# A macaron block on one core: products of zeros ahead of the first step, loads in another order, and a new order of steps

## The chip, the cores and the metric

The kernel runs on one NeuronCore of one Trainium2 chip. The time is device time in microseconds (us) of one execution. Three runs of the kernel before gave 276.05 us in the median (275.83 to 277.79). In the text TensorE is PE, VectorE is DVE, ScalarE is ACT, GpSimd is POOL, and SP is the engine that issues most of the loads.

## The reference, cut to what matters

`x` is (4, 256, 256) in float32. The first 256 tokens of `x` (batch 0) also pass through a mixture-of-experts FFN before and after the attention.

```
x = x + 0.5 * ffn(layernorm(x), topk_idx, topk_weight, gate_w, up_w, down_w)
x = x + attn(layernorm(x), Wqkv, Wo, q_norm_w, k_norm_w, w0, w1, w2, lr_w, lr_b, ...)
x = x + 0.5 * ffn(layernorm(x), ...)

attn: q, k, v = split(x @ Wqkv.T)
      windowed attention, 16 heads of 16: softmax(rope(rms(q)) @ rope(rms(k)).T, causal, window 128) @ v
      fast weights, 4 heads of 64, chunks of 128 tokens: gradients of (w0, w1, w2) from silu(k), silu(v)
          with learned rates, w updated, then applied to silu(q), and rms-normed
      out = (attention + fast weights) @ Wo.T
ffn:  16 experts, inner size 176, 4 of them per token, as one dense product of inner size 2816
      whose hidden units are scaled by the token's expert weights
```

## The kernel before, in words

The work is cut into eight tiles of 128 tokens (`ORDER`: batch and half, starting with both halves of batch 1) and four FFN passes of 128 tokens (the two token tiles of batch 0, before and after the attention). An FFN pass has 11 units; unit `i` uses one slice (768 KB) of the weights `wff`, which stay in SBUF after their first load.

Each engine works through a list of steps written out by hand in `STEPS` (lines 80 to 107). `number` gives each letter its index, so the n-th `P2` in a list is tile n. Nothing chooses an order at run time: an engine that comes to a step waits there on semaphores, and all later steps in its list wait behind it. All products are in float32; one product of the program is two records of matmul in the profile (a transpose is one). The letters on PE are:

- `C`: two transposes of the expert coefficients (L808). `G1`: transposes of the layernormed FFN input (L815).
- `F`: one gate and up unit, 16 records (L832). `D`: one down unit, 4 records (L843).
- `P1`: transposes of the layernormed tile (L853). `P2`: the projections (L865 with 512 columns, L867 with 268). `P4`, `PR`, `P3`: transposes of v, of the rotated q and k, of the normalised q and k.
- `S`, `T`, `V`: scores, transposes of the probabilities, and the product with v, four units a tile (L908 or L915, L926, L938). `Ta`, `Tb`, `Tc1`, `Tc2`: the products of the fast weights (L979 and L982, L993, L1011, L1017). `O1`, `O2`, `O3`: transposes and output projection (L950, L955, L962).
- `S`, `V`, `Ta` and `Tb` use parts of the array: their operands lie on 32 or 64 rows, or their results on 32 or 64 columns. They are called tiled steps here.

On the other engines a step has the same letter as the one on PE that it feeds or drains. `G` and `L` are the statistics of a layernorm on DVE and its power on POOL. POOL's `Q` is two operations on 128x512 (L414, L415), its `F` scales the hidden units for `D` (L400). ACT's `T` copies the transposed probabilities of tiles with half 0 (L555); for half 1 DVE does it with two masked products (L727, L729). ACT's `P2` is a run of nine operations (L490 to L505), and DVE's `P2` then makes silu (L664, L665), which POOL's `Q` and PE's `P4` wait for.

Loads are issued by SP in the order of the code from line 331 on. Two are issued by ACT:

```
act.dma_start(consts[:], consts_d).then_inc(l_consts, 16)
act.dma_start(xs[:, 1], x_d[1]...).then_inc(l_x[1], 16)
```

PE's `P2` of tile 0 waits for `wqkv`, `F` of unit i in pass 0 for its own slice, and DVE's first `L` steps for `xs[:, 1]`.

Of the kernel before, what the change touches and what calls it, by code (L numbers as in the profile page):

```python
# [42 lines left out]
P = 128  # L43
B, S, D = 4, 256, 256
H, HD = 16, 16
NH, FD = 4, 64
E, I, TOPK = 16, 176, 4
# [4 lines left out]
NEARLY = 2 * D + FD + 3 * NH  # L52
# [26 lines left out]

STEPS = {  # L80
    "pe": """
        C G1 P1 P2 F F F D D F P4 D F F PR F D P3 S P1 F P2 S D D F T S Ta V P4 F T S D D V PR F D T S V G1
        Tb D D Tc1 T S P3 Tc2 V F P1 T P2 O1 S V O2 F T O3 Ta P4 V F S D D T PR F V S Tb F Tc1 D T P3 Tc2 F
        P1 V S P2 O1 T F D O2 Ta S D F V O3 T S D P4 F V PR D T F V Tb F Tc1 D D Tc2 T S P3 V D O1 D T O2 S
        O3 P1 V P2 T S Ta G1 F P4 V S T F Tb F D Tc1 V PR F Tc2 S P3 T F V P1 S O1 P2 T S Ta D D F V D O2 F
        T O3 F Tb D V D T S P4 Tc1 V F Tc2 PR D T P3 S P1 V P2 O1 S F T Ta O2 D D F O3 S V D P4 T Tb G1 S F
        PR V Tc1 T D P3 S V Tc2 P1 T F V P2 O1 T S F S Ta O2 V D T O3 V F S P4 T D PR F S V F Tb S D T Tc1 F
        Tc2 V S T P3 F O1 Ta V D D O2 S T O3 D V Tb T F V Tc1 T F V Tc2 D D O1 F D O2 D O3 D""",
    "act": """
        G1 CX P1 P2 F F F Q N F F P4 PR F F P3 P1 F P2 S F T Q Ta S V N F P4 E T S V PR F T S G1 S V Tc1 T  # L90
        Tc2 V P3 P1 S F P2 O2 V F Ta Q S P4 N V F S PR F F V Tc1 P3 Tc2 P1 F V S P2 F T Ta Q O2 S F V E N S
        T P4 F V PR T F F V Tc1 S Tc2 T P3 V S O2 T P1 V S P2 G1 Ta T F S V N Q F F T P4 Tc1 V PR F S Tc2 P3
        T S F P1 V S P2 Ta F E S O2 V F F V Q N P4 V Tc1 S Tc2 PR P3 P1 F V S P2 F S Ta Q O2 V N F S P4 G1
        PR V F Tc1 S P3 V Tc2 P1 F V S P2 T E F S O2 V Ta Q T S V F P4 PR T F N S S V F T Tc1 S F Tc2 V P3
        Ta F S V O2 V S F V Tc1 F V Tc2 F O2""",
    "dve": """
        C G G1 L L P1 P1 R P2 F F F N G F F N2 F F F S S Z P2 G1 F S Ta F K S F N S Tb FE N2 Tc1 L Tc2 P1 S
        Tc3 L F T O1 S P2 T O3 F Ta F S T N F P1 Tb N2 F Tc1 T Tc2 S Tc3 S F O1 Z P2 F Ta S O3 F K F S N F
        Tb N2 Tc1 F Tc2 S Tc3 O1 FE L O3 P1 G S L S G1 L P2 Ta F P1 N F L Tb F S Tc1 N2 F S Tc2 Tc3 S O1 F T
        Z S Ta F K F T P2 P1 O3 F Tb T N S Tc1 Tc2 N2 T Tc3 S F O1 S P2 F Ta T O3 G S F G1 N Tb T S N2 T P1  # L100
        Tc1 F Tc2 T Tc3 S FE F O1 Z S P2 F S Ta O3 F S K F S N Tb F S Tc1 N2 F Tc2 S Tc3 T O1 Ta T F S O3 T
        Tb F T Tc1 F Tc2 Tc3 O1 F O3 FE""",
    "pool": """
        R G L L P2 F F Q F NR N F F F G P2 F F Q NR F Ta F F N L Tc2 F L P2 Q F NR Ta N F F Tc2 F F P2 Q F
        NR Ta F N F F F Tc2 L G L Q P2 Ta F NR N F F L L Tc2 P2 F F Ta F F Q NR N Tc2 F F P2 Q F Ta G NR N F
        Tc2 P2 F F Q NR F Ta N F F F Tc2 Ta F F Tc2 F F F""",
}


# [18 lines left out]

LATE = (4,)
EARLY = 6  # L130

KV_FREE = [max([m + 1 for m in range(n) if KV_SLOT[ORDER[m][0]] == KV_SLOT[ORDER[n][0]] and ORDER[m][0] != ORDER[n][0]],
               default=0) for n in range(NT)]
# [5 lines left out]
def build(nc, x_d, wff_d, wqkv_d, wo_d, w02_d, w1_d, par_d, consts_d, mask_d, out_d):  # L139
    ctx = ExitStack()  # L140
    with ctx:
        def sb(name, shape, dt=F32):
            return ctx.enter_context(nc.sbuf_tensor(name, shape, dt))
# [4 lines left out]
        def sem(name):  # L148
            return ctx.enter_context(nc.semaphore(name))
# [3 lines left out]
        wqkv = sb("wqkv", [P, DK, 3 * D + 3 * NH])  # L153
        wo = sb("wo", [P, DK, D])
        par = sb("par", [P, NPAR])
# [16 lines left out]
        xs = sb("xs", [P, B, 2, D])  # L172
        coef1 = sb("coef1", [P, 2, TOPK, E])
        coef = sb("coef", [P, 2, E])
        coef_e = sb("coef_e", [P, 2, E, P // E])
        coefx = sb("coefx", [P, 2 * P])

        fst = sb("fst", [P, 2, 6])
        fmv = sb("fmv", [P, 2, 2])
# [70 lines left out]
        DN = bank("DN")  # L250
# [13 lines left out]
        l_x = [sem(f"l_x{b}") for b in range(B)]  # L264
        l_consts, l_norm, l_par, l_mask = (sem(n) for n in ("l_consts", "l_norm", "l_par", "l_mask"))
        l_wqkv, l_wo, l_init = (sem(n) for n in ("l_wqkv", "l_wo", "l_init"))
        l_wff = [sem(f"l_wff{i}") for i in range(FT // 2)]
        stored = sem("stored")

        zeroed, ones_ready, trig_ready = sem("zeroed"), sem("ones_ready"), sem("trig_ready")  # L270
        coef_ready, coefx_psum, coefx_ready = (sem(n) for n in ("coef_ready", "coefx_psum", "coefx_ready"))

# [26 lines left out]
        def gate_up(m):  # L299

            return SC[:, (m % 3 - 1) * 512:(m % 3) * 512] if m < EARLY and m % 3 else GU[:]

# [26 lines left out]
        @block.sync  # L329
        def _(sp):  # L330
            sp.dma_start(xs[:, 0], x_d[0].rearrange("(t p) d -> p t d", p=P)).then_inc(l_x[0], 16)
            sp.dma_start(wff[:, 0:2, :], wff_d[:, 0:2, :]).then_inc(l_wff[0], 16)
            sp.dma_start(par[:, 0:NEARLY], par_d[0:NEARLY].partition_broadcast(P)).then_inc(l_norm, 16)
            sp.dma_start(wqkv[:], wqkv_d).then_inc(l_wqkv, 16)
            sp.dma_start(par[:, NEARLY:], par_d[NEARLY:].partition_broadcast(P)).then_inc(l_par, 16)
            for i in range(1, FT // 2):
                sp.dma_start(wff[:, 2 * i:2 * i + 2, :], wff_d[:, 2 * i:2 * i + 2, :]).then_inc(l_wff[i], 16)
                if i == 3:
                    sp.wait_ge(zeroed, 3)
                    for h in range(NH):  # L340
                        p, a = h // 2, h % 2
                        rows = slice(FD * a, FD * a + FD)
                        sp.dma_start(w02[rows, INIT, p, :, FD * a:FD * a + FD], w02_d[h]).then_inc(l_init, 16)
                        sp.dma_start(w1oh[rows, INIT, p, FD * a:FD * a + FD], w1_d[h, 0]).then_inc(l_init, 16)
                        sp.dma_start(w1ho[rows, INIT, p, FD * a:FD * a + FD], w1_d[h, 1]).then_inc(l_init, 16)
                if i == 2:
                    sp.dma_start(mask[:], mask_d).then_inc(l_mask, 16)
                    sp.dma_start(wo[:], wo_d).then_inc(l_wo, 16)
                    for b in (2, 3):
                        sp.dma_start(xs[:, b], x_d[b].rearrange("(t p) d -> p t d", p=P)).then_inc(l_x[b], 16)  # L350
            for n, (b, t) in enumerate(ORDER):
                if b:
                    sp.wait_ge(x2_ready, n + 1)
                    sp.dma_start(out_d[b, t * P:(t + 1) * P, :], xs[:, b, t]).then_inc(stored, 16)
            for t in range(2):
                sp.wait_ge(ffn_added, 3 + t)
                sp.dma_start(out_d[0, t * P:(t + 1) * P, :], xs[:, 0, t]).then_inc(stored, 16)
            sp.wait_ge(stored, 16 * 2 * B)
# [93 lines left out]
        def _(act):  # L452
# [5 lines left out]
                act.wait_ge(act_chain, links[0])  # L458

            act.dma_start(consts[:], consts_d).then_inc(l_consts, 16)  # L460
            act.dma_start(xs[:, 1], x_d[1].rearrange("(t p) d -> p t d", p=P)).then_inc(l_x[1], 16)
            for step in SCHEDULE["act"]:
                kind, n = step[0], step[1] if len(step) > 1 else 0
                if kind == "CX":
# [74 lines left out]
                elif kind == "S":  # L539
                    q, t = n * NUNIT + step[2], ORDER[n][1]  # L540
# [38 lines left out]
        def _(dve):  # L579
            links = [0]  # L580

            def link(ins):
                links[0] += 1
                ins.then_inc(dve_chain, 1)
                dve.wait_ge(dve_chain, links[0])

            for step in SCHEDULE["dve"]:
                kind, n = step[0], step[1] if len(step) > 1 else 0
                if kind == "C":
# [33 lines left out]
                elif kind == "G":  # L623
                    t = n % 2
# [5 lines left out]
                elif kind == "G1":  # L630
                    t = n % 2
# [68 lines left out]
                elif kind == "S":  # L700
                    q, t = n * NUNIT + step[2], ORDER[n][1]
# [38 lines left out]
                elif kind == "O3":  # L740
                    b, t = ORDER[n]
# [15 lines left out]
                elif kind == "Tb":  # L757
                    old, new, t = w_old(n), KV_SLOT[ORDER[n][0]], ORDER[n][1]
# [36 lines left out]
        def _(pe):  # L795
            def wait_all(*pairs):
                for s, v in pairs:
                    pe.wait_ge(s, v)

            pe.wait_ge(l_consts, 16)  # L800
            for step in SCHEDULE["pe"]:
                kind, n = step[0], step[1] if len(step) > 1 else 0
# [14 lines left out]
                elif kind == "F":  # L817

                    i, t = step[2], n % 2
# [3 lines left out]
                    if n == 0:  # L823
                        pe.wait_ge(l_wff[i], 16)
                    if m > EARLY:
                        pe.wait_ge(gated, m)
# [9 lines left out]
                elif kind == "D":  # L836
                    i = step[2]
# [4 lines left out]
                    for a in range(2):  # L842
                        mm = pe.matmul(DN[:, 0:D], fh[:, m % 3, a * P:(a + 1) * P], wff[:, 2 * i + a, 2 * D:3 * D],  # L843
                                       start=(i == 0 and a == 0), stop=(i == NU - 1 and a == 1))
# [10 lines left out]
                elif kind == "P2":  # L855
# [10 lines left out]
                    for k in range(DK):  # L866
                        mm = pe.matmul(Y[:, 0:D + 3 * NH], xnT[:, k], wqkv[:, k, 512:], start=(k == 0),  # L867
                                       stop=(k == DK - 1))
# [23 lines left out]
                elif kind == "S":  # L892
# [71 lines left out]
                elif kind == "Ta":  # L964
# [11 lines left out]
                    for p in range(NPAIR):  # L976
# [95 lines left out]
```

## Time and profile before

| | us |
|---|---|
| median of three runs | 276.05 |
| the profiled execution, whole | 276.66 |
| its span, first to last instruction | 274.9 |
| PE busy | 258.3 (94%) |
| DVE busy | 206.2 (75%) |
| POOL busy | 145.6 (53%) |
| ACT busy | 134.5 (49%) |

The span is counted from the first instruction. Busy time is the union of an engine's records; matmuls are pipelined, so the records of neighbours overlap, and the price of a step on PE is better read as the distance from its first record to the first record of the next step.

### The profile page before, as it was taken

To read this page: it belongs to the slowest core of one execution; us is meant where nothing else is said; L and a number is where in the kernel's file an instruction comes from. 1 tells how busy PE (TensorE), PEld (TensorE's weight loads), DVE (VectorE), ACT (ScalarE), POOL (GpSimd) and SP (SyncE) were. 2 spreads that over 40 slices of the span, in tenths; PEclk is the share of its full clock that TensorE was granted. 3 is DMA by queue.
4 is the path that set the end of the run, shared out by engine and by line. 5 is a ranking of instruction groups with operands and counts; after the bars stand their busy time and mean duration, and the time that the engine had idled before them with its cause. 6 is when DMAs were issued, how large, how long until landed. Compare 5 with 4: busy or idle time off the path is not lost.

```text
span 274.9 us, 6742 instructions
## 1 busy us (share of the span) xinstructions
PE 258.3 (94%) x2474; PEld 212.7 (77%) x2474; DVE 206.2 (75%) x607; ACT 134.5 (49%) x406; POOL 145.6 (53%) x206
## 2 busy tenths in 40 slices
PE   0499999999999999998989999999999999999996
PEld 0278978877779888896578878786968788798894
DVE  2635548988897868676588798977999787798963
ACT  1143328755553558444664763256545585553321
POOL 6217927773497239632289521992783177721331
PEclk9999999999999999999999999999999999999999
DMA  7999900000000000000000000000000000000001
GB/s 231 383 372 376 409 10 4 0 4 2 0 23 0 2 1 21 1 4 0 0 2 2 1 4 0 23 0 2 2 1 2 1 2 19 2 4 0 21 2 57
DMA packets 5936, 13.69 MB, mean 50 GB/s; under 512 B 1680, under 2 KB 3856, under 8 KB 5904
## 3 DMA queue, kind: packets, MB, share of 16 engines
q1 hardware_dynamic: 5488, 12.90, 12.7%
q8 instruction: 20, 0.33, 0.5%
q10 hardware_dynamic: 416, 0.37, 0.5%
q14 instruction: 12, 0.10, 0.1%
HBM read 12.22 MB, written 1.05 MB: 48 GB/s over the span
## 4 chain that ended last, share of the span: by engine, by line
PE 82%; DVE 4%; issue 2%; ACT 2%; POOL 0%; DVEq 0%; ACTq 0%
PE GU L832 25%; PE DN L843 13%; PE XY L865 5%; PE PT L926 5%; PE PT L938 5%; PE SC L915 4%; PE SC L908 4%; PE XY L1011 3%; PE XY L867 2%; PE TR L962 2%; PE XY L993 2%; PE XY L979 2%; PE TR L874 2%; PE XY L1017 1%; PE TR L950 1%
## 5 line engine op out<-in xcount | busy, mean ns | idle before, releaser
L832 PE MATMUL GU<-fxT,wff 128*128 128x128 f32 x640 | 79.4, 277 | 0.8 <-ACT fxT L471 0.5
L832 PEld LDWEIGHTS GU<-fxT,wff 128*128 128x128 f32 x640 | 75.2, 192 | 4.0 <-DVE fb L644 1.2
L843 PE MATMUL DN<-wff,fh 128*128 128x256 f32 x176 | 45.3, 389 | 0.3 <-POOL fh L400 0.2
L400 POOL TENSOR_TENSOR fh<-fb,coefx 128x256 f32<-128x256 f32 x44 | 33.5, 770 | 18.1 <-DVE fb L644 17.8
L843 PEld LDWEIGHTS DN<-wff,fh 128*128 128x128 f32 x176 | 30.9, 190 | 6.0 <-issue 1.7
L477 ACT ACTIVATE fth<-GU 128x256 f32<-128x256 f32 x40 | 15.4, 384 | 38.0 <-PE GU L832 37.8
L643 DVE SCALAR_TENSOR_TENSOR fb<-fth,GU 128x256 f32<-128x256 f32 x40 | 16.6, 416 | 10.2 <-ACT fth L477 9.9
L547 ACT ACTIVATE pS<-SC,nmax 128x128 f32<-128x128 f32 x64 | 18.2, 371 | 6.8 <-DVE nmax L721 6.7
L547 ACT ACTIVATE pS<-pS,nmax 128x128 f32<-128x128 f32 x64 | 20.3, 391 | 1.1 <-DVE nmax L711 0.9
L926 PE MATMUL PT<-consts,pS 128*128 128x128 f32 x128 | 19.4, 274 | 0.7 <-ACT oS L561 0.7
L405 POOL TENSOR_SCALAR msqk<-ssqk 128x2 f32<-128x2 f32 x8 | 1.6, 198 | 32.9 <-ACT s L500 32.8
L865 PE MATMUL XY<-wqkv,xnT 128*128 128x512 f32 x32 | 17.5, 672 | 0.6 <-ACT xnT L482 0.5
L711 DVE CUSTOM_DVE_ANT_0 pS<-SC,mask 128x128 f32<-128x128 f32 x64 | 14.7, 285 | 4.4 <-PE SC L908 4.4
L644 DVE TENSOR_TENSOR fb<-fb,GU 128x256 f32<-128x256 f32 x40 | 16.8, 420 | 1.4
L926 PEld LDWEIGHTS PT<-consts,pS 128*128 128x128 f32 x128 | 15.1, 141 | 2.7 <-ACT pS L547 0.8
L440 POOL TENSOR_TENSOR dd<-dg,lr 128x128 f32<-128x128 f32 x16 | 6.5, 409 | 20.0 <-issue 10.9
L938 PE MATMUL PT<-pT,vS 128*32 128x128 f32 x384 | 17.1, 281 | 0.0
L561 ACT ACTIVATE oS<-PT 128x128 f32<-128x128 f32 x32 | 8.9, 278 | 13.6 <-PE PT L938 13.6
L448 POOL TENSOR_SCALAR ms<-ss 128x4 f32<-128x4 f32 x8 | 1.6, 204 | 25.6 <-DVE ss L785 25.6
L414 POOL TENSOR_TENSOR rp<-s,par 128x512 f32<-128x512 f32 x8 | 10.3, 1291 | 8.0 <-DVE s2v L665 8.0
L915 PE MATMUL SC<-kT,qTm 32*64 32x192 f32 (+1 forms) x256 | 14.3, 337 | 0.0
L418 POOL TENSOR_TENSOR nrm<-ss,halfc 128x8 f32<-128x8 f32 x8 | 13.2, 1644 | 1.6 <-DVE ss L673 1.6
(150 smaller groups left out, 554.7 us busy)
## 6 DMA issues: line engine op xcount, KB each, us to landing
wff<-wff_dram SPq DMA_DIRECT2D x11, 768.0 KB, 10.5
out<-xs SPq DMA_DIRECT2D x8, 128.0 KB, 1.7
wqkv<-wqkv_dram SPq DMA_DIRECT2D x1, 780.0 KB, 8.1
xs<-x_dram SPq DMA_DIRECT2D x3, 256.0 KB, 12.4
par<-par_dram SPq DMA_DIRECT2D x1, 512.0 KB, 8.9
par<-par_dram SPq DMA_DIRECT2D x1, 294.0 KB, 6.6
xs<-x_dram ACTq DMA_DIRECT2D x1, 256.0 KB, 7.3
mask<-mask_dram SPq DMA_DIRECT2D x1, 256.0 KB, 12.1
```

What stands on the lines that cost most here:

```text
L400: pool.tensor_tensor(heads(fh[:, m % 3], 2, P), heads(fb[:, m % 2], 2, P), coefx[:, t * P:(t + 1) * P].unsqueeze(1).broadcast_to([P, 2, P] ...
L477: act.activation(fth[:, m % 2], gate_up(m)[:, 0:D], ACT.Tanh, scale=0.5).then_inc(fth_ready, 1)
L547: last = act.activation(e, e if t == 0 else SC[:, at:at + P], ACT.Exp, scale=-1.0, bias=nmax[:, q % 2, a:a + 1])
L643: link(dve.scalar_tensor_tensor(fb[:, s], fth[:, s], 1.0, gate_up(m)[:, 0:D], ALU.add, ALU.mult))
L644: dve.tensor_tensor(fb[:, s], fb[:, s], gate_up(m)[:, D:2 * D], ALU.mult).then_inc(gated, 1)
L711: last = dve.tensor_tensor_reduce(pS[:, q % 2, a * P:(a + 1) * P], SC[:, at:at + P], add_mask, 1.0, -MASKED, ALU.add, ALU.min, nmax[:, q % ...
L832: mm = pe.matmul(gate_up(m)[:, (2 * g + a) * P:(2 * g + a + 1) * P], wff[:, 2 * i + a, (2 * g + k) * P:(2 * g + k + 1) * P], fxT[:, t, k * ...
L843: mm = pe.matmul(DN[:, 0:D], fh[:, m % 3, a * P:(a + 1) * P], wff[:, 2 * i + a, 2 * D:3 * D], start=(i == 0 and a == 0), stop=(i == NU - 1 ...
L865: pe.matmul(X, xnT[:, k], wqkv[:, k, 0:512], start=(k == 0), stop=(k == DK - 1))
L915: mm = pe.matmul(SC[q_cols, at + k_cols.start:at + k_cols.stop], qTm[rows, s, a % 2, c, q_cols], kT[rows, KV_SLOT[b], c, k_cols], start=Tr ...
L926: mm = pe.transpose(PT[:, j * P:(j + 1) * P], pS[:, q % 2, j * P:(j + 1) * P], ident)
L938: mm = pe.matmul(PT[32 * a:32 * a + 32, 0:P], vS[:, KV_SLOT[b], k, HU * u + a], pT[:, q % 2, k, a * P:(a + 1) * P], start=(k == 0), stop=( ...
```

## The change

PE starts with 11 products of a 128x128 tile of zeros with itself into the bank `DN`. That tile is written by DVE as its first instruction; PE waits for it. SP loads both halves of `x` and the projection weights ahead of the first FFN slice, and the second block of parameters moves behind slice 1; ACT no longer issues the load of `xs[:, 1]`. PE's list begins with `P1 G1 P2 C` instead of `C G1 P1 P2`, and all four lists have a new order with the same steps in them.

```diff
@@ STEPS @@
     "pe": """
-        C G1 P1 P2 F F F D D F P4 D F F PR F D P3 S P1 F P2 S D D F T S Ta V P4 F T S D D V PR F D T S V G1
-        Tb D D Tc1 T S P3 Tc2 V F P1 T P2 O1 S V O2 F T O3 Ta P4 V F S D D T PR F V S Tb F Tc1 D T P3 Tc2 F
-        P1 V S P2 O1 T F D O2 Ta S D F V O3 T S D P4 F V PR D T F V Tb F Tc1 D D Tc2 T S P3 V D O1 D T O2 S
-        O3 P1 V P2 T S Ta G1 F P4 V S T F Tb F D Tc1 V PR F Tc2 S P3 T F V P1 S O1 P2 T S Ta D D F V D O2 F
-        T O3 F Tb D V D T S P4 Tc1 V F Tc2 PR D T P3 S P1 V P2 O1 S F T Ta O2 D D F O3 S V D P4 T Tb G1 S F
-        PR V Tc1 T D P3 S V Tc2 P1 T F V P2 O1 T S F S Ta O2 V D T O3 V F S P4 T D PR F S V F Tb S D T Tc1 F
-        Tc2 V S T P3 F O1 Ta V D D O2 S T O3 D V Tb T F V Tc1 T F V Tc2 D D O1 F D O2 D O3 D""",
+        P1 G1 P2 C F F F P4 D D D F F PR D F F P3 S P1 F P2 D F S Ta T D P4 F D V S T D F V S PR T D V Tb D
+        D G1 Tc1 S T P3 Tc2 V F P1 T P2 O1 S Ta O2 F V S T O3 F D P4 Tb V S T F V Tc1 D PR F T S Tc2 P3 D P1
+        V S O1 P2 S T O2 F Ta S V F D O3 T F D D F P4 V Tb T D V Tc1 PR F Tc2 T S V F P3 D D O1 D D O2 S T
+        O3 S P1 V P2 G1 S T Ta V F T P4 V F T V PR F Tb S F Tc1 D P3 T F P1 Tc2 V S F O1 P2 T S F Ta O2 V D
+        D O3 T D D S Tb F P4 Tc1 V F T D Tc2 V PR F P3 S P1 O1 P2 T S Ta O2 F S V O3 D T P4 D Tb S V Tc1 D
+        PR T G1 S V Tc2 T P3 F P1 S V P2 O1 T S F Ta V S O2 D D T O3 V D T Tb F V P4 Tc1 F D D F PR Tc2 T S
+        V P3 F O1 S Ta D T F D D V S T F O2 Tb V S T Tc1 F D V Tc2 O3 T F V D O1 F O2 D O3 D D""",
...
     "act": """
-        G1 CX P1 P2 F F F Q N F F P4 PR F F P3 P1 F P2 S F T Q Ta S V N F P4 E T S V PR F T S G1 S V Tc1 T
+        P1 G1 P2 CX Q F F P4 F F N PR F F F P3 P1 F P2 F S E Ta T Q F S V P4 T S F V N T PR S Tc1 G1 V T P3
...
     "dve": """
-        C G G1 L L P1 P1 R P2 F F F N G F F N2 F F F S S Z P2 G1 F S Ta F K S F N S Tb FE N2 Tc1 L Tc2 P1 S
+        G L L P1 G1 C R P2 F F F F N G P1 N2 F F F F S G1 Z P2 F S Ta F K S F N S Tb FE N2 L Tc1 S P1 Tc2
...
     "pool": """
-        R G L L P2 F F Q F NR N F F F G P2 F F Q NR F Ta F F N L Tc2 F L P2 Q F NR Ta N F F Tc2 F F P2 Q F
+        R G L L P2 Q F F F NR F N G F F F P2 F Q NR F Ta F F N L Tc2 P2 L F Ta Q F F NR F N Tc2 P2 Q F F Ta
...
@@ engine SP @@
             sp.dma_start(xs[:, 0], x_d[0].rearrange("(t p) d -> p t d", p=P)).then_inc(l_x[0], 16)
+            sp.dma_start(xs[:, 1], x_d[1].rearrange("(t p) d -> p t d", p=P)).then_inc(l_x[1], 16)
+            sp.dma_start(wqkv[:], wqkv_d).then_inc(l_wqkv, 16)
             sp.dma_start(wff[:, 0:2, :], wff_d[:, 0:2, :]).then_inc(l_wff[0], 16)
             sp.dma_start(par[:, 0:NEARLY], par_d[0:NEARLY].partition_broadcast(P)).then_inc(l_norm, 16)
-            sp.dma_start(wqkv[:], wqkv_d).then_inc(l_wqkv, 16)
-            sp.dma_start(par[:, NEARLY:], par_d[NEARLY:].partition_broadcast(P)).then_inc(l_par, 16)
             for i in range(1, FT // 2):
                 sp.dma_start(wff[:, 2 * i:2 * i + 2, :], wff_d[:, 2 * i:2 * i + 2, :]).then_inc(l_wff[i], 16)
+                if i == 1:
+                    sp.dma_start(par[:, NEARLY:], par_d[NEARLY:].partition_broadcast(P)).then_inc(l_par, 16)
@@ engine ACT @@
-            act.dma_start(xs[:, 1], x_d[1].rearrange("(t p) d -> p t d", p=P)).then_inc(l_x[1], 16)
@@ engine DVE @@
+            dve.memset(warm[:], 0.0).then_inc(warm_ready, 1)
             for step in SCHEDULE["dve"]:
@@ engine PE @@
+            pe.wait_ge(warm_ready, 1)
+            for _ in range(WARM):
+                pe.matmul(DN[:, 0:P], warm[:], warm[:], start=True, stop=True)
             pe.wait_ge(l_consts, 16)
```

`WARM` is 11, and `warm` is a new tile of 128x128 in SBUF.

## Rows read from the trace of the kernel before

**Rows 1.** The page: busy time by engine, and the granted clock in 40 slices.

```profile
PE 258.3 (94%) x2474; PEld 212.7 (77%) x2474; DVE 206.2 (75%) x607; ACT 134.5 (49%) x406; POOL 145.6 (53%) x206
PEclk9999999999999999999999999999999999999999
```

**Rows 2.** Busy by stretch: us, length, then PE, PEld, DVE, ACT, POOL, clock, DMA, GB/s.

```profile
130.00:146.00 16.00, 13.58 (x136) 10.35 (x137) 11.02 (x41) 9.39 (x28) 8.84 (x15) 1.00 0.00 1
146.00:272.00 126.00, 124.93 (x1288) 103.54 (x1286) 104.32 (x281) 62.44 (x193) 65.13 (x89) 1.00 0.02 5
```

**Rows 3.** Timeline of the start: start us, us, engine, line, operation, count, idle before.

```profile
8.52 0.43 DVE L621 BATCH_NORM_STATS2 lst<-xs 128x6 f32<-128x256 f32 x1 [1.14 <-DMA xs<-x_dram]
...
11.80 3.78 PE L865 MATMUL XY<-wqkv,xnT 128*128 128x512 f32 x4 [0.47 <-ACT xnT L482]
...
17.08 1.95 PE L832 MATMUL GU<-fxT,wff 128*128 128x128 f32 x16
```

**Rows 4.** Groups by shape up to 17 us: the transposes of tile 0.

```profile
L853 PE MATMUL TR<-consts,xn 128*128 128x128 f32 x2 | 0.7, 446 | 2.5 <-DVE xn L654 2.5
```

**Rows 5.** Timeline of PE: the projections of tile 1 and the step behind them.

```profile
37.95 1.88 PE L865 MATMUL XY<-wqkv,xnT 128*128 128x512 f32 x4
...
40.66 0.71 PE L908 MATMUL SC<-kT,qTm 32*128 32x128 f32 x8
```

**Rows 6.** DMA issues by time of issue (0.7, 1.2, 3.6, 19.0 us): KB each, us to landing.

```profile
xs<-x_dram SPq DMA_DIRECT2D x1, 256.0 KB, 3.5
...
wff<-wff_dram SPq DMA_DIRECT2D x1, 768.0 KB, 5.3
xs<-x_dram ACTq DMA_DIRECT2D x1, 256.0 KB, 7.3
...
wff<-wff_dram SPq DMA_DIRECT2D x1, 768.0 KB, 11.9
...
wff<-wff_dram SPq DMA_DIRECT2D x1, 768.0 KB, 4.9
```

**Rows 7.** Timeline from silu of tile 0 to POOL's `Q`.

```profile
20.77 0.42 DVE L665 SCALAR_TENSOR_TENSOR s2v<-th,vS 128x256 f32<-128x256 f32 x1
...
22.06 1.51 POOL L400 TENSOR_TENSOR fh<-fb,coefx 128x256 f32<-128x256 f32 x2 [1.69 <-DVE fb L644]
...
22.84 1.99 PE L843 MATMUL DN<-wff,fh 128*128 128x256 f32 x8 [0.23 <-POOL fh L400]
...
23.53 1.27 POOL L414 TENSOR_TENSOR rp<-s,par 128x512 f32<-128x512 f32 x1
...
24.88 1.27 POOL L415 TENSOR_TENSOR par<-rp,par 128x512 f32<-128x512 f32 x1
```

**Rows 8.** Timeline of PE: transposes ahead of a tiled step, and of one that isn't.

```profile
49.55 0.60 PE L926 MATMUL PT<-consts,pS 128*128 128x128 f32 x4
50.08 0.71 PE L908 MATMUL SC<-kT,qTm 32*128 32x128 f32 x8
...
74.51 0.60 PE L926 MATMUL PT<-consts,pS 128*128 128x128 f32 x4
74.95 1.03 PE L962 MATMUL TR<-wo,yT 128*128 128x256 f32 x4
```

**Rows 9.** Groups: the copies between `T` and `V`.

```profile
L727 DVE TENSOR_TENSOR pT<-PT,mask 128x512 f32<-128x512 f32 x16 | 11.0, 688 | 3.5 <-PE PT L926 3.4
...
L555 ACT ACTIVATE pT<-PT 128x512 f32<-128x512 f32 x16 | 9.5, 593 | 4.0 <-PE PT L926 3.7
```

**Rows 10.** Timeline of the middle: where PE waits, and a copy that comes late.

```profile
130.68 0.44 PE L853 MATMUL TR<-consts,xn 128*128 128x128 f32 x2 [0.84 <-DVE xn L654]
...
134.31 0.60 PE L926 MATMUL PT<-consts,pS 128*128 128x128 f32 x4
...
137.94 0.60 ACT L555 ACTIVATE pT<-PT 128x512 f32<-128x512 f32 x1
...
141.77 0.63 PE L926 MATMUL PT<-consts,pS 128*128 128x128 f32 x4 [0.67 <-ACT oS L561]
```

More of the change, by code:

```diff
@@ L87 @@
-        PR V Tc1 T D P3 S V Tc2 P1 T F V P2 O1 T S F S Ta O2 V D T O3 V F S P4 T D PR F S V F Tb S D T Tc1 F
-        Tc2 V S T P3 F O1 Ta V D D O2 S T O3 D V Tb T F V Tc1 T F V Tc2 D D O1 F D O2 D O3 D""",
-    "act": """
-        G1 CX P1 P2 F F F Q N F F P4 PR F F P3 P1 F P2 S F T Q Ta S V N F P4 E T S V PR F T S G1 S V Tc1 T
[L91 to L95, printed above, removed]
@@ L96 @@
-    "dve": """
-        C G G1 L L P1 P1 R P2 F F F N G F F N2 F F F S S Z P2 G1 F S Ta F K S F N S Tb FE N2 Tc1 L Tc2 P1 S
[L98 to L102, printed above, removed]
+        P1 G1 P2 C F F F P4 D D D F F PR D F F P3 S P1 F P2 D F S Ta T D P4 F D V S T D F V S PR T D V Tb D
@@ new lines @@
+        V P3 F O1 S Ta D T F D D V S T F O2 Tb V S T Tc1 F D V Tc2 O3 T F V D O1 F O2 D O3 D D""",
+    "act": """
+        P1 G1 P2 CX Q F F P4 F F N PR F F F P3 P1 F P2 F S E Ta T Q F S V P4 T S F V N T PR S Tc1 G1 V T P3
+        Tc2 S V P1 F P2 Ta O2 S F V F Q S V P4 N F V S Tc1 PR Tc2 P3 P1 V S F S P2 O2 F T Ta F V Q E T S F F
+        V T P4 S N Tc1 PR V F Tc2 T V S F P3 O2 T P1 V S S P2 T G1 Q Ta V F T P4 V S F T N PR F F V S Tc1 P3
+        F P1 Tc2 F S V P2 E Ta O2 V S F Q F P4 Tc1 N S V F V Tc2 PR F P3 P1 S P2 Ta O2 S V N Q S P4 V F Tc1
+        S PR V G1 Tc2 P3 P1 V F S P2 E T S Ta O2 V S F T V T F S Q V P4 N Tc1 F F PR T Tc2 P3 V S F Ta F S V
+        F S V Tc1 F O2 S Tc2 V F V F O2""",
@@ new lines @@
+    "dve": """
+        G L L P1 G1 C R P2 F F F F N G P1 N2 F F F F S G1 Z P2 F S Ta F S K F S N Tb FE N2 L Tc1 S P1 Tc2
+        Tc3 T F L O1 S Ta F P2 O3 S T F Tb T S F N P1 Tc1 N2 T Tc2 S Tc3 S F O1 S Z P2 F Ta F K F S O3 Tb F
+        Tc1 N F Tc2 N2 S Tc3 F O1 FE L S P1 O3 G L L S G1 P1 S P2 F Ta F L N F Tb S N2 F Tc1 T P1 F Tc2 S
+        Tc3 F O1 T Z S K Ta T F O3 P2 Tb S F N Tc1 T F N2 Tc2 Tc3 S O1 F T S P2 Ta O3 S T G Tb S F N G1 T
+        Tc1 N2 S P1 Tc2 T Tc3 S F O1 Z S K Ta FE F O3 P2 S Tb F F Tc1 N F N2 Tc2 S Tc3 O1 F S T Ta F S T Tb
+        F T Tc1 S F Tc2 O3 T Tc3 F O1 F O3 FE""",
@@ L103 @@
     "pool": """
-        R G L L P2 F F Q F NR N F F F G P2 F F Q NR F Ta F F N L Tc2 F L P2 Q F NR Ta N F F Tc2 F F P2 Q F
-        NR Ta F N F F F Tc2 L G L Q P2 Ta F NR N F F L L Tc2 P2 F F Ta F F Q NR N Tc2 F F P2 Q F Ta G NR N F
-        Tc2 P2 F F Q NR F Ta N F F F Tc2 Ta F F Tc2 F F F""",
+        R G L L P2 Q F F F NR F N G F F F P2 F Q NR F Ta F F N L Tc2 P2 L F Ta Q F F NR F N Tc2 P2 Q F F Ta
+        F NR F F N Tc2 F F L L L G P2 Q NR Ta F N F F Tc2 F F P2 Ta F F Q NR N Tc2 L F F P2 Q Ta NR G N Tc2
@@ L107 @@
+        F F F Ta P2 Q F F NR N Tc2 F F F Ta F Tc2 F F F F""",
 }
@@ L130 @@
 EARLY = 6
+WARM = 11
 KV_FREE = [max([m + 1 for m in range(n) if KV_SLOT[ORDER[m][0]] == KV_SLOT[ORDER[n][0]] and ORDER[m][0] != ORDER[n][0]],
@@ L176, in build @@
         coefx = sb("coefx", [P, 2 * P])
+        warm = sb("warm", [P, P])
         fst = sb("fst", [P, 2, 6])
@@ L268, in build @@
         stored = sem("stored")
+        warm_ready = sem("warm_ready")
         zeroed, ones_ready, trig_ready = sem("zeroed"), sem("ones_ready"), sem("trig_ready")
```

## The prediction

> **What bounds the kernel now.** I read the shares first: PE is busy for 94% of the span, the next engine for 75% [rows 1]. Then the stretches, to see whether the 94% is even: from 146 to 272 us PE works 124.9 of 126 us, while from 130 to 146 us it is idle for 2.4 of 16 [rows 2]. So the middle and the end are bound by PE's work, with one thin place, and what is left is the start. The timeline of the start shows the first projections at 11.80 us, behind DVE's statistics of batch 1, which wait for the load of `xs[:, 1]` until 8.52 [rows 3]. Since PE is dense from there on, a microsecond taken from the start moves the end by a microsecond, unless something else comes late.
>
> A second thing is hidden in those rows. The first projections take 17.08 - 11.80 = 5.28 us [rows 3], those of tile 1 take 40.66 - 37.95 = 2.71 us [rows 5]. It is the same work; the page's line of the granted clock shows its top digit in every slice [rows 1], but by the durations the first ran at the lower level (1.2 GHz) and the second at the upper (2.4 GHz). PE had been nearly idle before the first.
>
> The sum is made against the profiled execution, 276.66 us, whose span is 274.9. It lies 0.6 above the median of 276.05; I take the difference over to the median unchanged.
>
> **The start: 3.5 us.** `xs[:, 0]` lands 0.72 + 3.5 = 4.2 us, while `xs[:, 1]`, issued at 1.2, takes 7.3 because it shares the engines with slice 0 [rows 6]. In the change it goes second on SP. 256 KB at slice 0's rate (768 KB, landed by 1.2 + 5.3 = 6.5, so at most 2.3 us behind `xs[:, 0]`) [rows 6] are some 0.75 us: it lands at 4.9. From there to the first projections it is 11.80 - 8.52 = 3.28 us of statistics, power, normalising, transposes and a copy [rows 3], which gives 8.2; POOL takes the layernorm of the FFN first, so 8.3. Upper bound: `xs[:, 1]` lands only when slice 0 did, 6.5, and the projections start at 9.8. Lower bound 8.1. Before, they started at 11.8: gain 3.5 (2.0 to 3.7). The projection weights, 780 KB behind `xs[:, 1]`, need 2.3 us more at that rate, 7.2, and are hidden by this chain; if they took another 1.1 us, they would show.
>
> **The zeros.** 11 products are 22 records. Two transposes at the lower level take 0.7 us with 446 ns for the last [rows 4], so one record follows another by 0.25 us: 22 x 0.25 = 5.5 us. PE can start when DVE has written the tile, about 0.95 us by my estimate, and is through at 6.4. The transposes of tile 0 are wanted at 7.0 (1.2 us ahead of the projections), so the zeros cost nothing; their cover is 0.6 us. If the clock rises under them they end earlier. What they buy is the clock: if it is up at 8.3, the projections take 2.71 in place of 5.28, a gain of 2.57. No row shows zeros on PE, so the value lies between 0 and 2.57. I take 2.57, the nearer end: behind the projections, the first dense work on PE, the FFN units already ran at the upper level, 1.95 us for 16 records [rows 3], and the zeros are dense work too. Against it, some 2 us with only four transposes lie between the zeros and the projections. The Trainium skill, "TensorE: Matmul & The Clock Gate", says in Part 1 that the clock rises after sustained work and falls again in an idle stretch, and in Part 4 that a transpose doesn't count as busy in the same way; by that the zeros do raise it, but the gap may lose it again. The sum would then be without the 2.57; that is the first rival.
>
> **C behind the projections: -0.25.** Two transposes that lay in idle time now stand on the path.
>
> **Slices: -0.7 and -1.0.** Slice 2 landed at 3.6 + 11.9 = 15.5 [rows 6], behind the same bytes as after the change, so it stays there. The first unit starts at 8.3 + 2.7 + 0.25 = 11.25, the third is due two units of 1.79 (16 records of 0.112) later at 14.8: a wait of 0.7 that wasn't there when the units started at 17.08. Slice 4 landed at 19.0 + 4.9 = 23.9 [rows 6]. PE comes to it at 22.9 (below), a wait of 1.0; one load more on SP may add 0.5. Later slices come every 1.9 us, and units with their down steps take 2.7.
>
> **The first down unit: -0.8.** POOL's list now has `Q` ahead of the first `F`, so its two operations of 1.27 (23.53 to 26.15, 2.6 us) [rows 7] stand ahead of the scaling that `D` waits for. Silu was ready at 21.2, 4.1 us behind the projections [rows 3, 7]; after the change at 11.0 + 4.1 = 15.1, `Q` until 17.7, the first scaling (1.51 for two) until 18.5. PE is through with three units and `P4` at 17.55: a wait of 1.0, where it was 0.23 [rows 7]. Three down units of 0.87, then one FFN unit, bring PE to slice 4 at 22.9.
>
> **The order: +0.2.** A `T` step takes 0.53 ahead of a tiled step and 0.44 ahead of another [rows 8]; `F` and `D` ahead of tiled steps show the same 0.09. Counted in the lists, 60 tiled steps follow one that isn't before, 50 after: +0.9. Against it stands the distance between a unit's `T` and its `V`. `V` needs the copy between: one of 0.59 on ACT or two of 0.69 on DVE [rows 9], with ends and hand-overs 0.9 and 1.65 us. Before, only one unit of 32 has less work between them, by 0.1. In the new list six do: unit 3 of tile 3 has nothing between (0.9), units 2 and 3 of others lack 0.6, 0.7, 0.25, 0.25 and 0.1: -2.8. And the thin middle gains: the transposes of tile 4 waited 0.84 there directly behind an output projection, a `T` step 0.67 for ACT [rows 10], the layernormed FFN input takes most of the rest; the new list puts a tiled step or more ahead of each: +2.1 of the 2.4 idle [rows 2]. Together 0.9 - 2.8 + 2.1 = +0.2. Bounds: -2 (the gains don't come) to +3 (DVE's and ACT's order makes the short distances free).
>
> **Sum.** 3.5 + 2.57 - 0.25 - 0.7 - 1.0 - 0.8 + 0.2 = 3.5 us. 276.05 - 3.5 = 272.5 us; the profiled execution would be 273.1. Its own range, from the bounds: 270.3 to 274.8.
>
> **Rivals.** *The clock isn't up at 8.3.* Then the projections end at 13.6, `C` takes 0.5, no slice is waited for, and the first down unit waits 1.35 in place of 0.23: 3.5 - 0.5 - 1.1 + 0.2 = 2.1, so 274.0 us. For it speaks the gap, against it that the zeros leave no gap among themselves. 25%.
>
> *The copies queue: slower.* The price of 0.9 or 1.65 holds only if ACT or DVE is free at once. At 134.31 PE transposed and the copy came at 137.94 [rows 10], 3.6 us later, since ACT was in its run of nine operations behind the projections; there enough other work stood between `T` and `V`. With the six short distances that would be up to 2.7 us more each. From two and a third hits on the time is above 278.8; three make 280.6. Against it: the lists were moved together, and only two of the six lie near projections. 7%.
>
> *The lead is lost on the way.* The distance from an FFN unit to the next and chains through the weights' update could hold PE so that it arrives in the middle when it did before; the early 3.3 us would go, leaving 276 (275.3 to 277). The dense rows [rows 2] speak against it. 9%.
>
> *The lists are denser than I count.* Overlap hides short waits: a `T` step is shown as 0.60 us busy where the next can start after 0.44 [rows 8], so up to 0.16 us at each of 285 steps shows nowhere as idle. If the new order takes 3 us of that, 269.5 us. For it: ten tiled steps fewer behind others; against: the six short distances. 9%.
>
> **The numbers.** What remains, 50%, is the forecast. Within 1% is 273.3 to 278.8, about what a measurement can tell. Faster: three quarters of the forecast's cases, a third of the clock rival's, all of the denser lists', 0.55. Slower: 0.07. Same: 0.38. The range leaves out the queueing copies, half of the lost lead and the lowest tail: 269.6 to 275.6.
>
> **What would show it.** The first projections start at 8.3, and last 2.7 (clock up) or 5.3 us. The zeros' 22 records end by 6.4. The third FFN unit starts at 15.5, the first down unit at 18.5, the fifth FFN unit at 23.9; PE's idle rows name the slices and POOL. From 130 to 146 us PE is idle for less, and the `V` rows of tiles 3 and 5 wait for the copies. It is wrong if PE's zeros run past 7.0, if the waits of `V` are longer than 1.7, or if the lead at the fifth unit isn't there at 146.

## The result: 0.7% faster, half of what was forecast

With 20 executions of each the changed kernel takes 274.28 us in the median (273.92 to 276.06), the kernel before 276.61 us (274.74 to 277.79); the ratio is 0.9933 (95%: 0.9917 to 0.9948), a gain of 1.9 us (the two medians alone differ by 2.3). Forecast were 3.5 us and 272.5 us, with a range of 269.6 to 275.6 and 0.55 for a gain of over 1%. The time lies in the range, on the gain the forecast was wrong by nearly half. The profiled execution took 274.61 us, 2.05 less than that of before; of the thirteen executions that lie at 273.9 to 274.6 us it is the slowest.

The page of the changed kernel, busy time by engine:

```profile
PE 259.0 (95%) x2496; PEld 215.0 (79%) x2496; DVE 202.3 (74%) x608; ACT 133.1 (49%) x406; POOL 145.5 (53%) x206
```

The count of PE has the 22 records of zeros. The timeline of the start, to set against [rows 3, 5, 7]:

```profile
1.04 5.06 PE L808 MATMUL DN<-warm 128*128 128x128 f32 x22 [1.04 <-DVE warm L592]
...
7.10 0.41 PE L862 MATMUL TR<-consts,xn 128*128 128x128 f32 x2 [1.00 <-DVE xn L660]
...
7.98 1.98 PE L874 MATMUL XY<-wqkv,xnT 128*128 128x512 f32 x4 [0.21 <-ACT xnT L487]
...
10.71 0.38 PE L817 MATMUL PT<-consts,coef_e 128*128 128x128 f32 x2
...
10.92 1.95 PE L841 MATMUL GU<-fxT,wff 128*128 128x128 f32 x16
...
15.32 2.05 PE L841 MATMUL SC<-fxT,wff 128*128 128x128 f32 x16 [0.66 <-DMA wff<-wff_dram]
...
18.25 2.94 PE L852 MATMUL DN<-wff,fh 128*128 128x256 f32 x12 [0.66 <-POOL fh L406]
...
21.65 2.05 PE L841 MATMUL GU<-fxT,wff 128*128 128x128 f32 x16 [0.46 <-DMA wff<-wff_dram]
```

The zeros last 5.06 us and are through a microsecond before the transposes. The projections start at 7.98 instead of 11.80 and take 2.73 us up to the coefficients (10.71) instead of 5.28: both early steps came, a lead of 6.2 us. Then PE is stopped four times before 26 us: by slice 2, by POOL, by slice 3 (21.65), and by slice 4. The last is in PE's timeline from 20 us on:

```profile
25.33 2.05 PE L841 MATMUL SC<-fxT,wff 128*128 128x128 f32 x16 [1.63 <-DMA wff<-wff_dram]
```

The issues of slices 3 (at 6.7 us) and 4 (at 18.7 us) in the changed kernel; the last number is us to landing:

```profile
wff<-wff_dram SPq DMA_DIRECT2D x1, 768.0 KB, 14.9
...
wff<-wff_dram SPq DMA_DIRECT2D x1, 768.0 KB, 6.6
```

They landed at 21.6 and 25.3 us. Slice 4 had landed at 23.9 before [rows 6], where nobody waited for it.

To follow the lead over the whole run, I went through PE's timelines and noted, at equal work (each step at the shortest distance it shows), by how much PE is earlier than in the kernel before. The same reading for four of the runs below:

```
us of work done   changed   slices   old_lists   lists_only
  3 (projections)   6.2       6.2       1.7         0.9
 20                 2.4       4.75      1.7        -0.4
 60                 2.4       4.8       1.6        -0.35
120                 3.6       5.9       1.6         0.8
150                 3.3       5.6       1.6         0.5
180                 1.8       4.1       1.6        -1.0
240 (end)           1.9       4.2       1.6        -0.8
```

Of 6.2 us, 3.7 are gone by 26 us of the clock; the middle gives 1.2 back and the stretch from 150 to 180 takes more than that. Each list repeats its own profile of gains and losses to a tenth of a us, whatever the start, so in these traces the runs with one list differ only by what happened in the first 20 us of work. A trace is one execution: that of `lists_only` took 277.38 us, while the median of its eight executions is 278.57.

The stretches of the changed kernel, columns as in [rows 2]:

```profile
27.12:130.00 102.88, 102.09 (x968) 84.97 (x967) 78.07 (x268) 56.28 (x170) 55.55 (x78) 1.00 0.09 37
130.00:146.00 16.00, 14.02 (x152) 11.24 (x152) 8.82 (x31) 11.76 (x35) 12.16 (x19) 1.00 0.00 1
146.00:206.00 60.00, 58.11 (x620) 47.01 (x619) 52.21 (x126) 29.04 (x93) 33.07 (x45) 1.00 0.01 4
```

PE is idle for 2.0 of 16 us in the thin middle (2.4 before), but for 1.9 of the 60 us behind it, where it had hardly been idle (1.1 us of the whole 126) [rows 2].

### The profile page after: what moved, and what is told of

Same layout as the page of the kernel before. It is cut to its first block, busy times and chain, and to the rows that moved or that the text cites. A ratio compares the mean times of both kernels' runs of the same rounds, so it can differ in the third digit from the quotient of the medians.

```text
span 272.8 us, 6787 instructions
## 1 busy us (share of the span) xinstructions
PE 259.0 (95%) x2496; PEld 215.0 (79%) x2496; DVE 202.3 (74%) x608; ACT 133.1 (49%) x406; POOL 145.5 (53%) x206
## 4 chain that ended last, share of the span: by engine, by line
PE 61%; DVE 15%; SPq 6%; POOL 6%; issue 6%; ACT 4%; DMA 2%; DVEq 0%; POOLq 0%; ACTq 0%
PE GU L841 19%; PE DN L852 9%; PE XY L874 4%; PE PT L947 3%; PE SC L924 3%; PE PT L935 3%; DMA wff<-wff_dram 2%; PE XY L1002 2%; PE SC L917 2%; PE XY L876 2%; PE XY L1020 2%; PE TR L971 2%; SPq L349 1%; PE SC L841 1%; SPq L350 1%
## 5 line engine op out<-in xcount | busy, mean ns | idle before, releaser
L852 PE MATMUL DN<-wff,fh 128*128 128x256 f32 x176 | 44.0, 383 | 0.7 <-POOL fh L406 0.7
L552 ACT ACTIVATE pS<-pS,nmax 128x128 f32<-128x128 f32 x64 | 20.3, 393 | 1.7 <-DVE nmax L717 1.6
L935 PEld LDWEIGHTS PT<-consts,pS 128*128 128x128 f32 x128 | 14.5, 141 | 3.7 <-issue 2.4
L874 PE MATMUL XY<-wqkv,xnT 128*128 128x512 f32 x32 | 15.4, 605 | 0.5 <-ACT xnT L487 0.2
L947 PEld LDWEIGHTS PT<-pT,vS 128*32 128x32 f32 x384 | 8.5, 108 | 7.5 <-ACT pT L560 3.1
```

The lines of the kernel that those rows point to most:

```text
L552: last = act.activation(e, e if t == 0 else SC[:, at:at + P], ACT.Exp, scale=-1.0, bias=nmax[:, q % 2, a:a + 1])
L874: pe.matmul(X, xnT[:, k], wqkv[:, k, 0:512], start=(k == 0), stop=(k == DK - 1))
L935: mm = pe.transpose(PT[:, j * P:(j + 1) * P], pS[:, q % 2, j * P:(j + 1) * P], ident)
L947: mm = pe.matmul(PT[32 * a:32 * a + 32, 0:P], vS[:, KV_SLOT[b], k, HU * u + a], pT[:, q % 2, k, a * P:(a + 1) * P], start=(k == 0), stop=( ...
```

## The experiments

All stand against the kernel before on the same chip; where two runs of mine are compared the medians are subtracted, and a few tenths of a us between runs are not told apart.

**Without zeros** (`a_w0`).

```diff
-WARM = 11
+WARM = 0
```

> The changed kernel without its 11 products of zeros, all else the same. Theory A, slices set the pace: the first projections run at the lower clock and take 5.3 us in place of 2.7, but the fifth FFN unit starts when slice 4 lands at 25.3 us, in either case, so nearly all is given back: 0.2 us slower than the changed kernel (274.5 us). Theory B, the clock rival's sum of the prediction: 1.4 us slower (275.7 us).

Measured: 274.94 us (12 executions, ratio 0.9950, 0.9933 to 0.9968). By the medians the zeros are worth 0.7 us in the changed kernel and by the ratios 0.5, with intervals that overlap: less than 2.57, and between the 0.2 and the 1.4 of the two theories. PE's timeline of this run:

```profile
8.21 3.78 PE L874 MATMUL XY<-wqkv,xnT 128*128 128x512 f32 x4
...
12.92 0.38 PE L817 MATMUL PT<-consts,coef_e 128*128 128x128 f32 x2
...
20.48 2.92 PE L852 MATMUL DN<-wff,fh 128*128 128x256 f32 x12 [1.60 <-POOL fh L406]
23.23 1.95 PE L841 MATMUL GU<-fxT,wff 128*128 128x128 f32 x16
25.01 1.95 PE L841 MATMUL SC<-fxT,wff 128*128 128x128 f32 x16
```

The projections are slow again (4.7 us up to the coefficients at 12.92), and yet the fifth FFN unit starts at 25.01, even before the 25.33 of the changed kernel. In these two traces nothing of the clock's gain is left at that point. But theory A had expected slice 4 to land at 25.3 us in either case, and here it was issued at 18.8 us and landed at 24.0; the last number is us to landing:

```profile
wff<-wff_dram SPq DMA_DIRECT2D x1, 768.0 KB, 5.2
```

No unit of this run waits for a slice; the one long wait is that of 1.60 us for POOL. So the zeros' gain is used up in the changed kernel's trace because slice 4 came at 25.3 there. With a landing at 24.0 the fifth unit could have started up to 1.0 us ahead of this run's. That the landing varies in the same way among the other executions, and that this is why the medians differ by more than 0.2, is not shown.

**Slices ahead, with and without zeros** (`slices`, `slices_w0`). The edit is shortened here, and its comments are not in the code.

```diff
             for i in range(1, FT // 2):
                 sp.dma_start(wff[:, 2 * i:2 * i + 2, :], ...).then_inc(l_wff[i], 16)
-                if i == 3:   # 12 loads of the fast weights
+                if i == 8:
-                if i == 2:   # mask, wo, x[2], x[3]
+                if i == 7:   # mask alone
+            # wo, x[2], x[3] behind the last slice
```

> The changed kernel with FFN slices 3 to 10 loaded ahead of what is needed later: the mask behind slice 7, the 12 loads of the fast weights behind slice 8, the output projection and batches 2 and 3 last. Theory A: slices 3 and 4 land by 17.5 and 19.5 us, the fourth and fifth FFN units no longer wait for them (2.1 us of idle time in the changed kernel's trace), and as PE is dense behind them the end comes 2.3 us earlier: 272.0 us. Rival, the lead is lost on the way in the chains of the middle: no change (274.3 us).

> The slices ahead as in the run before, and no zeros. Theory A: with the slices no longer late the clock counts in full: first projections 5.3 us, C half a us, the first down unit at 21.0 in place of 18.3: 2.7 us slower than with zeros, 274.7 us. If the zeros are worth the same in both orders of loads (0.2 or 1.4 us), theory A is wrong.

Measured: 272.40 us with zeros (6 executions, ratio 0.9888, 0.9847 to 0.9929), 274.12 without (12, 0.9929, 0.9909 to 0.9949). PE's timeline with zeros:

```profile
18.28 2.98 PE L852 MATMUL DN<-wff,fh 128*128 128x256 f32 x12 [0.62 <-POOL fh L406]
21.09 1.95 PE L841 MATMUL GU<-fxT,wff 128*128 128x128 f32 x16
22.87 1.95 PE L841 MATMUL SC<-fxT,wff 128*128 128x128 f32 x16
```

The fifth unit starts 2.46 us earlier than in the changed kernel, and the end of the trace comes 2.3 us earlier (spans 270.5 and 272.8). The rival that the lead would be lost later is refuted: once the slices are there, it stays but for 0.55 us. And the zeros are now worth 1.7 us by the medians instead of 0.7. By the ratios it is 1.1 instead of 0.5, and the intervals overlap; the traces, with ends 1.6 us apart here (spans 270.5 and 272.1) and -0.2 in the changed kernel (272.8 and 272.6), say the same. My 2.7 was too much, because in the trace without zeros the clock rose within the projections, which took 4.0 us and not 5.3, and PE waited for no slice.

**The new lists alone** (`lists_only`): the four lists on the kernel before.

> The kernel before with the four new lists alone: old order of loads, no zeros. The first projections start at 11.8 us as before, C stands behind them (0.4), the first down unit waits for POOL's Q (0.7 more than before). By the trace of the changed kernel the rest of the new lists costs 0.5 us over the old ones: 1.5 us slower than the kernel before, 278.1 us. By the prediction's term (+0.2 in favour of the new order) it would be 277.4 us.

Measured: 278.57 us (8 executions, ratio 1.0072, 1.0047 to 1.0097), 2.0 us slower than before. By the table of leads they gain 0.9 at the projections, lose 1.3 by 20 us of work, gain 1.2 in the middle and lose 1.8 to 180. That makes 0.8 us at the end, and the profiled execution is 0.7 us slower than that of before; the other 1.2 us of the median are in no trace. The expectation of 278.1 us was nearer than the 277.4 by the prediction's term.

**The old lists with the new loads and zeros** (`old_lists`, `old_lists_slices`).

> The new order of loads and the zeros, with the four lists of the kernel before. Theory A, slices set the pace: the first projections start at 8.7 us (the coefficients stand ahead of them on DVE) and end at 11.4, but slice 3 (21.6) and slice 4 (25.3) hold the fourth and fifth FFN units: lead over the kernel before 2.5 us, 274.0 us, within 0.3 of the changed kernel. If the new lists carry the gain, it stays at 276.4 us.

> The lists of the kernel before with zeros, new loads, and the FFN slices ahead as in the run named slices. Theory A plus the reading that the new lists lose 1.8 us from 150 us on and at POOL's Q: lead 3.1 + 2.6 - 0.5 = 5.2 us, 271.2 us, faster than slices with the new lists (272.4 us). Rival, the new order of steps is the better one by the ten cheaper tiled steps: 273.3 us.

Measured: 275.18 us (12 executions, ratio 0.9949, 0.9925 to 0.9973) and 275.06 us (12, 0.9944, 0.9921 to 0.9966). Both expectations failed, in two steps that the trace shows. PE's timeline of `old_lists`:

```profile
1.04 4.59 PE L808 MATMUL DN<-warm 128*128 128x128 f32 x22 [1.04 <-DVE warm L592]
...
9.06 0.69 PE L862 MATMUL TR<-consts,xn 128*128 128x128 f32 x2 [1.54 <-DVE xn L660]
10.22 3.78 PE L874 MATMUL XY<-wqkv,xnT 128*128 128x512 f32 x4 [0.47 <-ACT xnT L487]
```

First, the projections start at 10.2, not 8.7: the old list of DVE has the FFN input ahead of the statistics of batch 1, and that costs 2.2 us against the new one. Second, the projections are slow although the zeros ran. The stretches of this run: length, busy PE, PEld, DVE, ACT, POOL, then the mean granted clock, DMA share and GB/s.

```profile
1.00:5.60 4.60, 4.56 (x24) 4.56 (x24) 1.75 (x6) 1.28 (x1) 3.54 (x4) 1.00 0.81 272
5.60:8.40 2.80, 0.68 (x5) 0.21 (x3) 1.43 (x6) 0.66 (x2) 1.45 (x4) 1.00 0.94 384
8.40:10.20 1.80, 0.69 (x2) 0.29 (x2) 0.75 (x2) 0.38 (x1) 0.94 (x3) 0.50 0.68 257
10.20:15.00 4.80, 4.78 (x7) 2.50 (x8) 3.69 (x12) 0.00 (x0) 0.00 (x0) 0.50 1.00 414
16.00:18.00 2.00, 2.00 (x21) 2.00 (x20) 0.00 (x0) 1.94 (x8) 0.19 (x1) 1.00 1.11 385
```

The clock was up, PE then had transposes and pauses from 5.6 to 10.2, and it fell to half (1.2 GHz) before the projections came. All 24 executions of these two kernels have a mean clock of 0.987 to 0.994. This is the Trainium skill's rule of "TensorE: Matmul & The Clock Gate" (Parts 1 and 4), that an idle stretch takes the clock back and that transposes don't count as busy in the same way; the trace agrees with the first, and as three pairs of transposes in 4.6 us didn't hold the clock up, it doesn't speak against the second. So the new lists do carry a part of the gain, at the very start: they bring the projections close behind the zeros. Against the same loads and zeros with the new lists the medians are 0.9 us apart (275.18 and 274.28) and, with the slices ahead, 2.7 us (275.06 and 272.40). The start itself, 3.8 us in the changed kernel, is no gain of the loads alone either: the projections start 0.9 us earlier with the new lists alone (10.90 in `lists_only`), 1.6 us earlier with the new loads and the old lists (10.22).

**More and fewer zeros** (`slices_w15`, `after_w15`, `slices_w7`; `WARM` 15, 15 and 7).

> The run slices with 15 products of zeros in place of 11: 30 records, dense until 5.9 to 7.5 us, so the idle stretch between them and the transposes of tile 0 (1.3 us in slices) all but closes. Theory C, in some executions the clock rises under the zeros and falls back over that gap: the median stays at 272.4 us, and the executions at 273.7 and 275.6 us, whose mean clock was 0.994 and 0.987, are gone. If the fall has another cause they stay; if the zeros now run past 7.0 us, the median grows by up to 0.5 us.

> The changed kernel with 15 products of zeros in place of 11, all else the same. Theory C, the slower third of its executions (275.3 to 276.1 us, mean clock 0.994 or 0.987) is the clock falling back in the idle stretch between zeros and transposes: with the stretch closed no execution has a mean clock below 0.999, and all lie at 273.9 to 274.6 us, since a start up to 0.5 us later is hidden by the wait for slices 3 and 4. If executions at 275.5 us stay at a full mean clock, something else makes them slow.

> The run slices with 7 products of zeros, 14 records, dense until 4.1 us, idle until 7.0. Theory C: the longer idle stretch takes the clock back in most executions where it had risen, as with the old lists (mean clock 0.988 in nearly all of those): median 274.2 us, about that of no zeros at all. If zeros count by having been there at all, 272.4 us as with 11.

The reason for these: 12 of the 20 executions of the changed kernel have a mean clock of 0.994 or less, and the seven at 275.3 us and above are all among them; two of six of `slices` too (273.73 and 275.64). Measured with 15 products: 273.54 us for `slices_w15` (272.62 to 274.62, ratio 0.9896, 0.9855 to 0.9937) and 274.21 for `after_w15` (273.82 to 275.52, ratio 0.9920, 0.9895 to 0.9945). All twelve executions have a mean clock of 1.000, so the fall is gone, as theory C says. But the median of `slices_w15` is 1.1 us above the 272.4 that was expected: three of its six executions lie at 272.6 to 272.7 and three at 274.4 to 274.6, and one of `after_w15` at 275.5. These four are 1.3 to 2.0 us slower than their neighbours at that full clock, and theory C doesn't explain them; their cause stays open. The mean counts from the first rise on, it seems (the runs without zeros have 0.999 to 1.000, with slow projections in their traces), so a late rise would not show in it. With 7 products: 273.84 us (273.51 to 274.94, ratio 0.9908, 0.9887 to 0.9930), nearer to none (274.12) than to 11 (272.40); two of its six executions show a fall (mean clock 0.994). In its profiled execution all 14 records of zeros run at the lower level, and the projections take 3.9 us: there the clock hadn't been raised at all. So the median came out near the expected one, and only in part for the expected reason.

**Two local edits in the new PE list** (`swap_v`, `slices_d`, one execution each).

```diff
-... V F T V PR F Tb ...        # swap_v, tile 3 unit 3
+... V F T PR V F Tb ...
-... P3 S P1 O1 P2 ... O3 D T ...   # slices_d
+... P3 S P1 D O1 P2 ... O3 T ...
```

> The run slices with one pair of neighbours changed on PE: the transposes of rotated q and k of tile 4 between T and V of unit 3 of tile 3, whose distance was nothing. Theory: V there waited 0.85 us for the copy, and 0.44 of it is filled: the lead behind it grows by 0.4 us in the trace. Rival: the chain through the copy and V sets the following steps anyway, no change.

> The run slices with one down unit (unit 6 of pass 2) moved on PE from behind the output projection of tile 4 to between the transposes of tile 6 and O1 of tile 4, where PE waits 0.75 us for ACT's copy. POOL has scaled its operand by 184.7 us. Theory, the last third loses by waits that stand directly in PE's list and are filled by any step that is ready: lead behind that place 0.6 us larger. If it only moves a wait, as the swap of V and PR did, 0.1 or less.

The wait of `V` that the prediction had counted at 0.9 is in PE's timeline of `slices`, and in `swap_v` a longer one stands in its place, ahead of `PR`:

```profile
139.89 0.42 PE L947 MATMUL PT<-pT,vS 128*32 128x128 f32 x8 [0.69 <-ACT pT L560]
```

```profile
139.34 1.34 POOL L437 TENSOR_TENSOR qks<-rp,th 128x512 f32<-128x512 f32 x1
...
140.73 0.66 PE L889 MATMUL TR<-consts,qks 128*128 128x128 f32 x4 [1.23 <-POOL qks L437]
```

POOL finishes the rotation at 140.7 in `swap_v`, and PE's next steps wait for that in either order. Measured against its own lead at 20 us of work the edit lost 0.55 us instead of gaining 0.4. In `slices_d` the down unit filled the wait ahead of `O1` (0.75 us before, nothing after), and 0.8 us came back within the next 16 us, among others here:

```profile
197.56 0.61 POOL L450 TENSOR_TENSOR vl<-s2v,lrh 128x256 f32<-128x256 f32 x1
...
198.23 0.45 PE L1002 MATMUL XY<-dd,fn 128*64 128x64 f32 x8 [0.27 <-POOL vl L450]
```

The lead at the end is not larger (2.4 of 3.0 kept, 4.2 of 4.75 in `slices`). Both waits were real, and neither was what bounds its stretch; in both places PE next waits for a step of POOL. The clock also fell in this execution: PE had its zeros, a pause with four transposes, then

```profile
6.00:8.60 2.60, 1.12 (x5) 0.70 (x6) 1.88 (x7) 0.66 (x2) 1.37 (x3) 1.00 1.02 359
8.60:12.00 3.40, 3.40 (x6) 1.61 (x5) 1.52 (x6) 0.00 (x0) 0.00 (x0) 0.51 0.98 319
```

with the projections on the lower level in the second stretch. Its start is that of the changed kernel (the same steps and zeros, with only loads behind slice 2 in another order), so the fall is shown with the new lists too.

**Together** (`best`): slices ahead, the down unit moved, `WARM` 13.

> Slices ahead, the down unit moved as in slices_d, 13 products of zeros: 26 records, dense until 5.1 to 6.7 us. If both small theories hold: 272.4 - 0.6 = 271.8 us in the median, with fewer executions whose mean clock is below 0.999 than the two in six with 11.

Measured: 272.57 us (272.35 to 274.39, 6 executions, ratio 0.9868, 0.9843 to 0.9893), not the 271.8 expected. The moved down unit brings nothing, so this is `slices` with a start 0.3 us later; no execution has a mean clock below 0.999, and five of six lie within 0.7 us. It beats both kernels, by 3.6 us and 1.7 us.

## Why the prediction was wrong

Point by point, in us of the profiled executions:

```
step                               forecast   trace
start of the first projections        3.5      3.8
the clock, projections 5.28 to 2.71   2.57     2.55
C behind the projections             -0.25    -0.2
slice 2                              -0.7     -0.85
first down units behind POOL's Q     -0.8     -0.6
slice 3                               0       -0.5
slice 4                              -1.0     -1.8
the order                            +0.2     -0.5
sum                                   3.5      1.9
```

**Slices, the step that failed first.** The mechanism was named, its size was off by 1.4 us: waits of 1.7 us were forecast, and the trace has 3.15. I took slice 3 and 4 to land where they landed before, and they came 1.2 and 1.4 us later (21.6 and 25.3). The order of the loads doesn't settle this by itself: with the same order, slices 3 and 4 landed at 20.3 and 24.0 in the trace of `a_w0`, at 20.7 and 24.1 in that of `old_lists`, at 20.8 and 24.9 in that of `after_w15`. Why they came later is open. Whether the other executions of the changed kernel had it as its profiled one is open too; that one took 0.3 us more than the median. As important is the form of the step. I put slice 4 down as one wait of a sum; it is a cap. Whatever the start gains, the fifth unit can't start before slice 4 has landed, 25.3 in this trace. `slices` shows what the cap holds back: moving only loads gives 1.9 us more, with the fifth unit at 22.87.

**The order, the second.** The forecast was +0.2, the trace has -0.5, and the new lists alone, with `C` and POOL's `Q` in them, make the kernel 2.0 us slower. The price of a short distance between `T` and `V` was about right (0.69 idle at 139.9, 0.9 counted), and the middle gives 1.2 us back, where I had counted 2.1 less 1.5 for two such distances. What I left out are new waits from 150 to 180 us of work (1.5 us), and that a wait on PE often stands ahead of another. The ten cheaper tiled steps are in the lists, and lost in this.

**The clock.** The forecast took it to be up, and in the profiled execution it was. The 446 ns of [rows 4], which its 5.5 us of zeros rest on, is the mean of the two transposes and not the time of the last; the zeros took 5.06 us. The first rival, which had 25%, is nevertheless partly true, and its sum (2.1 us, 274.0 us) is nearer to the measured median than the forecast. In 12 of 20 executions the mean clock says that it fell for a time. The seven at 275.3 us and more are all among these; the other five lie at 273.9 to 274.2, with the fastest, and so do the eight without a fall, at 274.0 to 274.6. So a fall goes with every slow execution here but doesn't make one by itself, and with 15 products there are slow ones without it. Nor is it why the median is at 274.28, as 13 executions lie at 273.9 to 274.6. `a_w0` is the rival as a run: no slice is waited for, POOL is (1.60, the rival had 1.35), and it gains 1.4 us where the rival had 2.1. The rivals of the queueing copies and of denser lists didn't come. That of the lead lost on the way was right in saying that early time doesn't reach the end, wrong in the place: it is lost to loads by 26 us, not in chains of the middle.

What stays open: the later landing of slices 3 and 4; the executions slow at full clock with 15 products (the kernel before spreads too, over 274.4 to 277.7 us with a mean clock of 1.000); and what bounds the new lists between 150 and 180 us of work, of which the runs say only that two single waits on PE are not it.

## What to carry to other kernels

When a start is made earlier, look first for the next fixed time on the path (a load that lands at a clock time, not after a step): all gains ahead of it are worth only what is left at that point, and moving a load that isn't needed yet can be worth more than the work saved. Let zeros that raise the clock reach close to the first real product; a pause with only transposes in it can lose what they bought, though closing it didn't make every execution fast here. A wait shown on PE is worth filling only if the step behind it isn't waiting too: try one such edit and see whether the lead behind it lasts.

## What the runs showed of the hardware

- Products of zeros raise TensorE's clock: 22 records in 5.06 us, and projections at the upper level 2 us later (2.73 us, against 4.71 in the same kernel without zeros and 5.28 in the kernel before). 14 records in 3.35 us did not, in the trace of `slices_w7` (3.9 us).
- It can fall again over a pause that holds only transposes. The traces of `old_lists` (0.50 from 8.4 us) and `slices_d` (0.51 from 8.6 us) show it there; for the other executions only the mean is on record. It is 0.994 or less in all 24 with projections 4.2 to 4.6 us behind the zeros, in 12 of 20 and two of six where that is 1.9 and 2.1 us in the trace, and in none of 18 where the zeros reach to within 0.9 us of the transposes (13 and 15 products).
- SP's issue of a load can stand for long: the twelve small loads of the fast weights (16 and 32 KB) take 0.6 us or more each on SP, and slice 4 is issued at 18.7 us behind them, 12 us after slice 3.
- A load's landing time varies with no change to the loads: slice 4 landed at 24.0, 24.1, 24.9 and 25.3 us in four traces with one order of loads, issued at 18.7 to 19.1.
